# Routing weights without padding and turned in one product, a reordered first gate, 32-row update products, and four consecutive tokens per partition

**Profile.** The page is one execution under the profiler, slowest core; times in us unless marked ns, Lnnn a source line. Parts: engine busy times, 40 slices in busy tenths (PEclk is TensorE's granted clock), DMA queues, the critical chain, the costliest instruction groups (busy, mean ns, idle before and its releaser), DMA issues.

```text
span 1081.3 us, 17793 instructions
## 1 busy us (share of the span) xinstructions
PE 1029.0 (95%) x6728; PEld 626.6 (58%) x6728; DVE 757.1 (70%) x1044; ACT 629.2 (58%) x905; POOL 691.2 (64%) x370
## 2 busy tenths in 40 slices
PE   4799998789999999999999999999999999998996
PEld 2667886356556546555565555545555555676883
DVE  6779897687767467475486578555747728689994
ACT  4495555448567456465466458467745566674551
POOL 5365566357778587587578668755858667654562
PEclk9799999889999999999999999999999999999998
DMA  5540530000010001000110010001000103513412
GB/s 161 150 144 22 196 118 0 20 1 22 22 40 23 21 23 41 21 22 23 33 30 22 21 41 22 21 22 41 22 21 23 42 23 99 195 58 111 165 40 78
DMA packets 36347, 59.51 MB, mean 55 GB/s; under 512 B 10502, under 2 KB 23847, under 8 KB 36263
## 3 DMA queue, kind: packets, MB, share of 16 engines
q1 hardware_dynamic: 36192, 58.35, 17.8%
q10 hardware_dynamic: 70, 0.02, 0.0%
HBM read 55.20 MB, written 2.62 MB: 53 GB/s over the span
## 4 chain that ended last, share of the span: by engine, by line
PE 85%; DVE 7%; POOL 3%; issue 2%; ACT 1%; DMA 1%; SPq 0%; DVEq 0%; POOLq 0%
PE ring L978 19%; PE ring L707 7%; PE ring L713 7%; PE ring L709 7%; PE ring L922 6%; PE ring L941 6%; PE ring L947 5%; PE ring L943 5%; PE ring L945 5%; PE ring L988 5%; PE ring L956 3%; PE ring L904 2%; PE ring L879 1%; POOL sum_picksT L602 1%; PE ring L906 1%
## 5 line engine op out<-in xcount | busy, mean ns | idle before, releaser
L602 POOL TENSOR_TENSOR sum_picksT<-sum_picksT,P_wb 128x1024 f32<-128x1024 f32 x128 | 322.6, 2521 | 18.6 <-POOL sum_picksT L602 0.4
L1614 DVE TENSOR_REDUCE mx<-ring 128x2 f32<-128x1024 f32 x256 | 299.1, 1225 | 39.9 <-PE ring L922 39.7
L1255 ACT ACTIVATE P_wb<-ring 128x1024 f32<-128x1024 f32 x256 | 262.2, 1027 | 63.4 <-PE ring L947 36.4
L602 POOL TENSOR_TENSOR sum_picksT<-P_wb 128x1024 f32<-128x1024 f32 x64 | 153.1, 2392 | 192.3 <-ACT P_wb L1255 192.3
L645 POOL TENSOR_TENSOR R<-t,R 128x512 fp32r<-128x512 f32 x128 | 165.3, 1313 | 134.4 <-ACT R L1081 134.3
L978 PE MATMUL ring<-P_wb,t 128*32 128x512 f32 x2048 | 225.6, 592 | 0.0
L978 PEld LDWEIGHTS ring<-P_wb,t 128*32 128x32 f32 x2048 | 66.5, 110 | 152.9 <-issue 152.3
L1076 ACT ACTIVATE t<-ring,bcol 128x512 f32<-128x512 f32 x128 | 81.5, 685 | 101.5 <-PE ring L713 94.9
L1267 ACT COPY OZ<-ring 128x512 f32<-128x512 f32 x64 | 37.3, 584 | 148.7 <-PE ring L978 142.3
L707 PE MATMUL ring<-R,whi 128*128 128x512 f32 x320 | 104.8, 409 | 9.5 <-DVE MR L1386 4.0
L922 PE MATMUL ring<-R 64*128 64x512 f32 x512 | 106.5, 408 | 1.8 <-DVE R L1608 1.0
(11 more groups left out here) (187 smaller groups left out, 1416.0 us busy)
## 6 DMA issues: line engine op xcount, KB each, us to landing
P_wb<-wd SPq DMA_DIRECT2D x64, 512.0 KB, 4.7
rzb_indp<-rzd SPq DMA_DIRECT2D x64, 256.0 KB, 3.8
xs<-in_L_attn_x SPq DMA_DIRECT2D x8, 256.0 KB, 5.3
zrc<-SZ SPq DMA_DIRECT2D x128, 2.0 KB, 1.7
out<-xs SPq DMA_DIRECT2D x8, 256.0 KB, 2.4
sum_picksT<-in_L_ffn_w SPq DMA_DIRECT2D x2, 512.0 KB, 5.0
MR<-mT SPq DMA_DIRECT2D x62, 4.0 KB
t<-in_L_ffn_w SPq DMA_DIRECT2D x1, 512.0 KB, 5.5
```

Of the source, the lines that this page charges most:

```text
L602: pool.tensor_tensor(US[:, g % 2, c, :, :], first, PU[:, TPB * c + t, :, :], ALU.add).then_inc(s_ua, 1)
L1255: act.activation(PU[:, u, :, :], ring[slot(("scores", g, u))][:, :, :], ACT.Exp, scale=SCALE).then_inc(s_exp, 1)
L1614: dve.tensor_reduce(mx[:, :, u] if g else mx0[:, u // TPB, :, u % TPB], ring[slot(("max", g, u))][:, :, :], AX.X, ALU.max).then_inc(s_max, 1)
```

**Old kernel.**

| | before |
|---|---|
| median of 3 runs | 1081.63 us |
| profiled execution: time / span | 1083.12 us / 1081.3 us |
| busy share: TensorE / VectorE / ScalarE / GpSimd | 95% / 70% / 58% / 64% |
| TensorE busy, granted clock, 20 to 40 us | 13.92 us, 0.72 |
| TensorE busy, granted clock, 40 to 60 us | 18.80 us, 0.94 |
| TensorE busy, granted clock, 120 to 240 us | 104.87 us, 0.91 |
| TensorE busy, granted clock, 280 to 860 us | 579.83 us, 1.00 |
| TensorE busy, granted clock, 1060 to 1070 us | 4.49 us, 0.82 |
| TensorE busy, granted clock, 1070 to 1082 us | 7.60 us, 0.78 |

**Computes.**

```python
def ffn(x):                                   # called on layernorm(x)
    probs = softmax(einsum('bsd,de->bse', x, gate_w) + gate_b, axis=1)   # over the tokens of a batch
    vals, idx = top_k(probs, 2)
    h = relu(einsum('bsd,edo->ebso', x, w1) + b1)
    h = relu(einsum('ebso,eop->ebsp', h, w2) + b2)
    y = relu(einsum('ebso,eop->ebsp', h, w3) + b3)
    w_tok = ...   # the chosen probabilities, zero elsewhere      (b, s, e)
    ind   = ...   # 1 where an expert is chosen                   (b, s, e)
    v = einsum('ebso,bse->eo', y, w_tok)      # one sum over ALL batches and tokens
    return einsum('bse,eo->bso', ind, v)
x = x + 0.5 * ffn(layernorm(x))
x = x + attention(layernorm(x))               # 16 query heads, one key/value head, scores/8, softmax
x = x + 0.5 * ffn(layernorm(x))
```

**Change tried.** The change touches only the expert blocks, their gates and their updates.

- x is loaded and stored so that partition p holds tokens 4p to 4p+3: 2 KB in one piece instead of four pieces of 512 bytes.
- Routing weights and indicators lose their padding columns and the GpSimd memsets and copies that kept these zero. A group's weights are turned by one transpose instead of four, written by one DMA instead of four; both groups' indicators by two transposes instead of eight.
- In the first gate, moments and roots are taken for two batches at a time; the copy of the turned x that the logits need comes ahead of the one for the experts; GpSimd starts its low parts once all four batches are normalized; the turning of the probabilities is placed ahead of the second unit's first layer, and the choice ahead of the first unit's split.
- In the update, one batch's product has 32 rows instead of 128, with four batches on different row groups; the diagonal matrix for it is made by one multiplication with a mask instead of a memset and four copies. After the first block six products instead of five come ahead of the attention and the last two ahead of its first transposes.
- The last unit's ReLU, third layer and reduction go by halves; the sum v takes two dependent steps instead of four.

```diff
+        ind = sb("ind", [P, NT, E])
...
-        vacc = sb("vacc", [P, E, B // 2])
+        vacc = sb("vacc", [P, E, B // 2 + 1])
...
         def turned_w(g):
-            return turned1[:, 1, TPB * g:TPB * (g + 1), :].rearrange("p b t -> p (b t)")
+            return turned[:, P * (GROUPS + g):P * (GROUPS + g + 1)]
...
-                 (NQ - 2, 1): [("picks", 0)]}
+                 (NQ - 3, 0): [("picks", 0)]}
...
-                sp.dma_start(xs[:, TPB * b:TPB * (b + 1), :], x[b].rearrange("(j p) d -> p j d", p=P)).then_inc(s_x[b], 16)
+                sp.dma_start(xs[:, TPB * b:TPB * (b + 1), :], x[b].rearrange("(p j) d -> p j d", p=P)).then_inc(s_x[b], 16)
...
             def send_weights(f, g, turned):
 
                 s = F[f]
                 sp.wait_ge(s["wT_ready"], g + 1)
-                for j in range(TPB):
-                    sp.dma_start(wd[:, TPB * g:TPB * (g + 1), j, :], turned[SLOT * j:SLOT * j + E, :]
-                                 .rearrange("e (b t) -> e b t", b=TPB)).then_inc(s["wd_written"], 16)
+                sp.dma_start(wd[g].rearrange("e b j t -> (e b j) t"), turned).then_inc(s["wd_written"], 16)
...
             def head():
 
-                pool.memset(indp[:, :, :], 0.0)
-                pool.memset(rzb[:, 1, :, :], 0.0).then_inc(s_pads, 1)
+                pool.wait_ge(F[0]["xn_done"], TPB)
                 x_low(0, 0)
                 x_low(0, 1)
                 weight_low(0)
+                weight_low(1)
                 x_low(0, 2)
-                weight_low(1)
                 x_low(0, 3)
                 weight_low(2)
                 split2(0, 0)
...
-            def zero_VB(f):
-                s = F[f]
-                pool.wait_ge(s["h2_ready"], 2 * NU)
-                pool.memset(VB, 0.0).then_inc(s["VB_zeroed"], 1)
...
-                    elif stage == "scale":
-                        pool.wait_ge(s_sc, NQ)
-                        pool.memset(indp[:, :, :], 0.0).then_inc(s_pads, 1)
-                        pool.memset(GW[1][1]["wp"], 0.0).then_inc(s_pads, 1)
-                        pool.wait_ge(s_pads, 4)
-                        pool.wait_ge(s["wtk_ready"], 1)
-                        pool.tensor_copy(indp[:, 0:TPB * TPB, 0:E], ind0[:, :, :]).then_inc(s_pads, 1)
...
-                    if g == NQ - 2:
-                        pool.wait_ge(s_op, B - 1)
-                        pool.memset(GW[1][0]["wp"], 0.0).then_inc(s_pads, 1)
...
+            def last_layer3(f, u):
+
+                s, e = F[f], u % E
+                wait_unit(pe, f, "layer3", u)
+                pair = expert_pair(f, 3, u)
+                for k in range(2):
+                    pe.wait_ge(s["h2_high"], 2 * u + k + 1)
+                    pe.matmul(pair[:, k, :], whi[:, 2, e, :], h2h[:, k, :], start=True, stop=False)
+                    pe.matmul(pair[:, k, :], wlo[:, 2, e, :], h2h[:, k, :], start=False, stop=False)
+                    pe.wait_ge(s["h2_ready"], 2 * u + k + 1)
+                    pe.matmul(pair[:, k, :], whi[:, 2, e, :], h2l[:, k, :], start=False, stop=True).then_inc(s["l3_done"], 1)
+
...
 
             def turn_weights(f, g, bank):
                 s = F[f]
-                pe.wait_ge(s["picked"], g + 1)
-                turn(bank, lambda k: GW[f][g]["wp"][:, TPB * k:TPB * (k + 1), :].rearrange("p t e -> p (t e)")
-                     ).then_inc(s["picks_transposed"], 1)
-
-            def turn_picks(f, g, bank):
-                turn(bank, lambda k: indp[:, TPB * (TPB * g + k):TPB * (TPB * g + k + 1), :].rearrange("p t e -> p (t e)")
-                     ).then_inc(F[f]["picks_transposed"], 1)
+                pe.wait_ge(s["wtk_ready"], g + 1)
+                pe.transpose(bank, wtk[:, g, :, :].rearrange("p e t -> p (e t)"), ident[:, :]).then_inc(s["picks_transposed"], 1)
+
+            def turn_indicators(bank):
+                for g in range(GROUPS):
+                    mm = pe.transpose(bank[:, P * g:P * (g + 1)], ind[:, TPB * TPB * g:TPB * TPB * (g + 1), :].rearrange("p t e -> p (t e)"),
+                                      ident[:, :])
...
             def head():
 
-                def turned(b):
-                    wait_drained0(pe, ("turn", b))
-                    turn_x(0, b, head_pair(("turn", b))[:, 0, :])
-
-                def logit(b):
+                for b in range(TPB):
+                    if b % 2 == 0:
+                        wait_drained0(pe, ("turns", b))
+                    turn_x(0, b, turned_bank(b))
+                pe.wait_ge(s_gb, 16 * (1 + TPB))
+                wait_drained0(pe, "logits")
+                for b in range(TPB):
                     logits(0, b, head_pair("logits")[:, 0, :])
-
-                turned(0)
-                turned(1)
-                pe.wait_ge(s_gb, 16 * (1 + TPB))
-                logit(0)
-                turned(2)
-                logit(1)
-                turned(3)
-                logit(2)
-                logit(3)
-                layer1(0, 0)
                 pe.wait_ge(s_w[1], 16)
                 pe.wait_ge(s_bc, 1)
-                wait_drained0(pe, "W2b1")
                 for e in range(E):
-                    mm = pe.matmul(head_pair("W2b1")[:, 0, e:e + 1], wraw[1][:, P * e:P * (e + 1)], bcol[:, R_B1 + e:R_B1 + e + 1],
+                    mm = pe.matmul(head_pair("rows")[:, 1, e:e + 1], wraw[1][:, P * e:P * (e + 1)], bcol[:, R_B1 + e:R_B1 + e + 1],
                                    start=True, stop=True)
                 mm.then_inc(s_b2m, 1)
-                layer1(0, 1)
+                layer1(0, 0)
                 wait_drained0(pe, ("turn_probs", 0))
                 turn_probs(0, 0, head_pair(("turn_probs", 0))[:, 0, :])
+                layer1(0, 1)
+                turn_weights(0, 0, head_pair(("turn_probs", 0))[:, 1, 3 * P:4 * P])
                 layer2(0, 0)
-                wait_drained0(pe, ("picks", 0))
-                turn_weights(0, 0, head_pair(("picks", 0))[:, 0, :])
 
             def turn(bank, columns):
                 for k in range(TPB):
...
+                    pe.wait_ge(s["ind_taken"], 1)
+                rows = slice(SLOT * (b % TPB), SLOT * (b % TPB + 1))
+                pe.matmul(bank[:, :], indT[rows, b // TPB, :], VB[rows].rearrange("p j d -> p (j d)"), start=True, stop=True,
+                          tile_position=(rows.start, 0)).then_inc(s["update_done"], 1)
 
 
...
 
             def attention():
                 pe.wait_ge(s_wa, 16 * 4)
+                apply_update(0, B - 2)
+                apply_update(0, B - 1)
                 x_turn(0, psX[1])
-                apply_update(0, B - 3)
-                apply_update(0, B - 2)
                 k_proj(0, psX[0])
-                apply_update(0, B - 1)
                 v_proj(0, psX[1])
...
                 e = R_B2 + u % E
+                if u == NU - 1:
+                    for k in range(2):
+                        act.wait_ge(s["h2_ready"], 2 * (u - 1) + k + 1)
+                        act.activation(t2[:, k, :], expert_pair(f, 2, u)[:, k, :], ACT.Relu, bias=bcol[:, e:e + 1]
+                                       ).then_inc(s["relu2_done"], 1)
+                        act.wait_ge(s["relu2_done"], 2 * u + k + 1)
+                        act.wait_ge(s["l3_done"], u)
+                        act.copy(h2h[:, k, :], t2[:, k, :]).then_inc(s["h2_high"], 1)
+                    return
                 for k in range(2):
...
                 root(0)
-                act.wait_ge(s_std, 1)
-                act.activation(gst[:, 1, 3:4], std[:, 0:1], ACT.Exp, scale=-1.0)
                 act.wait_ge(s_bt, 1)
                 act.copy(bcol[:, :], head_pair("rows")[:, 0, 0:ROWS]).then_inc(s_bc, 1)
+                root(1)
+                exp_again()
                 act.wait_ge(s_bc, 1)
                 act.activation(nb1[:, :], bcol[:, R_B1:R_B1 + E], ACT.Identity, scale=-1.0).then_inc(s_nb, 1)
                 act.activation(nb3[:, :], bcol[:, R_B3:R_B3 + E], ACT.Identity, scale=-1.0).then_inc(s_nb, 1)
+
+                def x_turned(b):
+                    act.wait_ge(s["xn_transposed"], b + 1)
+                    act.copy(xnT(0, b), turned_bank(b)).then_inc(s["xnT_ready"], 1)
+
+                def x_high(b):
+                    act.copy(xh[:, b, :], turned_bank(b)).then_inc(s["x_high"], 1)
+
+                x_turned(0)
+                x_turned(1)
+                x_high(0)
+                x_turned(2)
+                x_high(1)
+                x_turned(3)
                 weight_high(0)
-                for b in range(TPB):
-                    take_x(0, b, head_pair(("turn", b))[:, 0, :])
-                    if b == 1:
-                        weight_high(1)
+                x_high(2)
+                x_high(3)
+                weight_high(1)
                 act.wait_ge(s["largest"], 1)
                 act.activation(GW[0][0]["prs"], head_pair("logits")[:, 0, :], ACT.Exp, bias=gst[:, 0, 0:1], accum_out=gst[:, 0, 1:2]
                                ).then_inc(s["gate_exp"], 1)
```

(177 more changed lines are left out.)

151 lines of the change are left out of this document (59 added, 92 removed).

**Outcome.** The edit saved 1.4% of the run time.

The changed kernel takes 1066.96 us in the median (1065.75 to 1067.43), against 1081.55 us before; the ratio is 0.9859, with a 95% interval from 0.9842 to 0.9876. Its profiled execution took 1065.75 us, with a span of 1064.1 us. Stages are therefore compared by marks in the traces, and the total by the medians.

A forecast was written before the change was run, and what follows sets the result against it. The attention, 280 to 860 us, is bound by TensorE and unchanged, so time moves only where TensorE waits. Head 5, passage 4, end 4 and fewer transposes 1.5 sum to 14.5 us: 1067 us predicted, range 1060 to 1074.

The forecast's parts named there:

- Head: Start of the kernel, up to the split opening the way to further layers: 5 us saved in all.
- The load: At the head: larger pieces should bring x about 1.5 us earlier.
- The normalization's size: At the head: without GpSimd's memsets beside it, the normalization should give back about 3 us.
- The order of the choice: At the head: turned probabilities and choice moved ahead, counted as no more than 0.5 us.
- Passage: The way from the first block into the attention: 4 us saved in all.
- The shorter sum, the mask and the halved reduction: In the passage, working as at the end: 1.4 us saved.
- The step that failed: In the passage: two update products, 1.72 us, and a third leave the chain between transposes and projections.
- the third product's 0.9 us: In the passage: a third update product like the two should cost about 0.9 us more and leaves the chain.
- End: End of the kernel: halved reduction, one multiplication, shorter sum and four products at once save 4 us.
- the proviso about lagging stores: At the end: about 3 us fall away in the update unless the stores lag.
- Fewer transposes: TensorE's own time: fewer transposes save about 1.5 us.
- The slower case: Head: deferred split idles TensorE, low clock lasts 70 us longer, costing about 20 us, about 1087 us; slower 0.04.

**Why the prediction was right in its sum and wrong in its parts.**

The time of 1066.96 us is the predicted 1067 us, but that the sum fits is luck: two terms were wrong by more than 3 us each, in opposite directions, and cancelled. The main cause of the gain is the head: the first reduction of the third layer comes 8.4 us earlier, at 35.97 instead of 44.41 us, and what the head gains or loses is mostly still there in the attention (with the old order of the normalization put back, 4.0 us are lost at the first reduction and 3.3 us at the attention's first weighing product). The end of the kernel, from its first update product on, gives another 3.3 us.

**Head, 5 us predicted, 8.4 us measured.** The prediction added 1.5 us for an earlier x, 3 us for a normalization freed of GpSimd's memsets, and 0.5 us for the reordering.

- The load was oversized. With x in pieces of 512 bytes again, the normalization starts 0.3 to 0.7 us later, not 1.5 us, and the first reduction no later than in the changed kernel. The normalization does start 1.6 us earlier than in the kernel before (8.13 instead of 9.74 us), but most of that comes from taking moments for two batches at a time: with the old order of the normalization, and large pieces, it starts at 9.49 us.
- The normalization's size was near but its cause was misread. The memsets had ended at 4.0 us; the long operations ran beside GpSimd's subtractions from 13.3 us on. With the old order of the normalization put back, and still without the memsets of the padding, eight operations take 6.13 us instead of 2.14 us, and the first reduction comes 4.0 us later, the later start included. Three of the eight began 0.04 us behind a subtraction and lasted as long as it: 1.31, 1.31 and 2.38 us beside subtractions of 1.27, 1.27 and 2.34 us. The Trainium skill, SBUF — State Buffer, section "Who interferes with whom", says that a VectorE operation in a 2-port mode shares a port pair with GpSimd, that whoever issues first holds it for the whole instruction, and that the other blocks fully. The trace agrees, with 2.38 us behind a subtraction of 2.34 us, and 0.34 us without one; which mode the operation ran in no trace shows.
- The order of the choice was right: undone, it costs 0.56 us at the first reduction, no more than the scatter of that mark (0.7 us among three kernels with the same head).
- The missing term, counted nowhere, is the place of eight small bias products. They now run while TensorE would wait between the logits and the first layer. Put back behind that layer, along with the old order of the choice, they move the first reduction by another 3.75 us, part of it by a lower clock.

By these marks 4.0, 0.6 and 3.75 us make 8.3 of the 8.4 us. But the three were not undone together, each mark comes from one execution, and the medians show less. Where the first reduction came 4.0 us later (the old normalization) the median rose by 1.7 us, and where it came 4.3 us later (the choice's order and the bias products) by 1.2 us. How much each carries in a typical execution stays open.

**Passage, 4 us predicted, 0.35 us measured.** The lead, by which the changed kernel reaches a place sooner than the kernel before, is 10.08 us at the reduction of the first block's last unit but one, 11.41 us at the first update product, 13.07 us at the first transposes and 10.43 us at the first weighing product. The shorter sum, the mask and the halved reduction gave the first 1.3 us, as predicted (1.4 us). Up to the transposes there was a gain that was not predicted, 1.7 us, from update products side by side and a table load of 1.28 us on ScalarE that moved ahead.

The step that failed is the one that took two products of 1.72 us off the chain and counted them, with 0.9 us for a third, as gain. From the transposes to the first weighing product 2.6 us were lost instead. TensorE had worked through 128-row update products from 191.6 us and stood at 2.4 GHz from 196 to 216 us; after the change the stage runs at 1.2 GHz, and the first projection takes 2.08 us instead of 0.86 us. Between the transposes and the first projection the chain got no shorter at all, 2.3 us in both kernels, as the slower transposes and ScalarE's copies filled the time. With eight idle products added in TensorE's gaps the clock's mean from 180 to 200 us is 0.93 instead of 0.50, the time from the first update product to the first weighing product is 3.1 us shorter, and the kernel takes 1064.06 us. Even there the predicted 2.6 us do not appear. Between the transposes and the first projection it takes 1.9 us, 0.4 us less than before the change, as the two products had stood beside ScalarE's copies; and from the first projection on it takes 31.9 us, just as before the change, so that nothing is seen of the third product's 0.9 us.

The Trainium skill, TensorE: Matmul & The Clock Gate, section "Part 1: The HAM clock gate", tells of two states, 1.2 GHz after idling and 2.4 GHz after sustained work. The rows agree on the two levels, 0.50 and 1.00. Which products bring the clock up was not tried by itself: in the run with eleven added products TensorE was busy from 180 to 188 us at 0.50 to 0.51, and the clock came back only behind that.

**End, 4 us predicted, 4.2 us measured.** Its terms add up to 4.4 us, which the prediction put at 4. The lead goes from 13.0 us at the last unit but one's reduction to 13.9 us at the first update product and to 17.2 us at the end: 0.9 us for the shorter reduction, sum and mask (1.4 us predicted) and 3.3 us for the update (3 us predicted). Four products at once let VectorE's additions set the pace, as predicted, and the proviso about lagging stores was the right one: stored in pieces of 512 bytes, the output ends 5.2 us behind the last addition instead of 3.2 us. That part of the change pays here, not at the load where the prediction put it.

**Fewer transposes, 1.5 us predicted.** Between the head and the last unit but one of the first block the lead grows by about 1.2 us, through the attention's weighing and through the second block by about 1.3 us each. The first of these fits fewer transposes; none of the three was separated by a run, and the profiled pair overstates the total by 2.6 us against the medians, so that this term stays open.

**The slower case**, a low clock at the head that lasts 70 us longer and 1087 us in all, did not come. The deferred split does leave TensorE idle at the head, but the clock is at 1.00 from 36 us on in the changed kernel, about 8 us sooner than before, not 70 us later.

**What to carry to other kernels.**

Look in the trace for what ran beside a slow operation at that moment, not for what ran on the other engine at all: a start time told the subtraction from the memset. Small products that depend on little belong into a wait that TensorE has anyway; ahead of a long chain of choices their place moved the traces' marks more than the chain's own order did. Before work is taken off TensorE in a stage where it waits for others, ask whether that work stood beside another engine's and costs nothing, and what the clock will be afterwards. Where products run side by side, ask whether additions and stores can follow.

**What the runs showed of the hardware.**

- VectorE operations of 0.34 us that began 0.04 us behind a GpSimd subtraction took as long as the subtraction: 1.31 us beside 1.27 us and 2.38 us beside 2.34 us, up to seven times as long.
- Eight idle products of 128x512 raised TensorE's mean granted clock from 0.50 to 0.93 between 180 and 200 us and made the passage 3.1 us shorter.
- The same 2.1 MB of stores, released by additions at the same pace (eight in 4.87 us), landed after 2.4 us each in the median in pieces of 2 KB and after 3.5 us in pieces of 512 bytes.
